# A clamp of the softplus moved from VectorE to GpSimd, its square and its sums to later states

## The chip, the cores and the metric

The kernel runs on the eight cores of one Trainium2 chip as one launch. Two cores share an image: both compute the scan layer of the whole image, and each then computes the attention layer for its half of the tokens. The time is that of the slowest core, in microseconds (us), from the device; lower is better.

## The reference, cut to what matters

The first layer is a group normalisation, a layer normalisation, an input projection to 2 x 768 channels, a convolution of four taps, and a selective scan with 16 states for each of 768 channels over 4096 tokens. The second layer is windowed attention. The change touches the step size `dt` of the scan alone:

```python
dt = jax.nn.softplus(jnp.einsum('blr,dr->bld', dt, dt_w) + dt_b)
def step(h, inp):
    dt_t, B_t, C_t, x_t = inp
    dA = jnp.exp(dt_t[:, :, None] * A[None])
    dBx = (dt_t * x_t)[:, :, None] * B_t[:, None, :]
    h = dA * h + dBx
    y_t = jnp.einsum('bdn,bn->bd', h, C_t)
    return (h, y_t)
```

## The kernel before

The tokens of an image are cut into 8 chunks of 512, the 768 channels into 6 tiles of 128. A pair of chunk i and tile d is called a **stage** here; there are 48, one after the other, and each runs over the 16 states n. All tiles are 128 partitions by 512 columns in 32-bit floats. Every engine has its own queue, written out by hand as the same triple loop (i, d, n); the engines meet through counting semaphores. The numbers at the top of the file (`SOFTPLUS_CLAMP_AT` and others) say behind which state's turn an extra step is written in an engine's queue.

For state n of a stage:

- ScalarE (ACT) writes the decay exp(dt*A) into one of four PSUM banks `p_da` (`decay`, L654), four states ahead of its use.
- GpSimd (POOL) writes dt*x*B for two states at a time into a ring of six tiles `dbx` (`times_b`, L1039, "pair product" below), up to five states ahead. It also multiplies five of the states by C (`times_c`, L1050), three states behind.
- VectorE (DVE) scans the state over the 512 tokens (`scan`, L883 into PSUM, L893 into the SBUF tile `h` for the states that GpSimd or TensorE take on) and multiplies eight states by C from PSUM (`times_c`, L903), one state behind.
- ScalarE copies the last column of each scan (`keep_state`, L672, and `keep_state_h`, L678). GpSimd's `times_c` of a state waits for that copy. Three states are multiplied by C on ScalarE (`times_ct`, L697, four instructions).
- TensorE (PE) transposes the products and adds them up in PSUM, and does the matmuls of the next chunk's projections and convolution (L1120, L1124) in slots between. The result of the stage before is multiplied by the gate on VectorE (`gate`, L839) behind state 5, once TensorE has finished it (L1212).

The softplus of the next stage is worked out in the midst of the current one. TensorE projects `dt` behind the gate (L1144); ScalarE takes Abs, Relu, Exp and Relu again (L619 to L626, behind state 5). VectorE clamps the exponential into `sp_small` (L858, one SBUF input, behind state 7). ScalarE takes Ln (L632) and, from `sp_small`, the Square (L634), behind state 7. VectorE makes three sums, each with two SBUF inputs (L864, L867, L871, behind state 9); the third completes `dt`. GpSimd then multiplies dt by x (`dt_x`, L1028), written behind the pair product of states 14 and 15, and goes on with `times_c` of state 12 and the pair products of the next stage.

What a step waits for: `dt_x` for the third sum; the Square for the clamp; the first sum for the Square; ScalarE's decays of the next stage for the third sum.

## Time and profile before

| | us |
|---|---|
| median of 3 runs | 1895.58 |
| lowest and highest | 1891.53, 1896.12 |
| span of the profiled execution, slowest core (1) | 1901.2 |
| spans of the eight cores | 1879.6 to 1901.2 |

The span runs from the first to the last instruction of a core in one profiled execution; it stands 0.3% above the median of the runs. The scans of core 1 run from 111.4 to 1698.6 us of it; before them lie loads, statistics and the first chunk's projections, behind them the attention layer. Shares of busy time in the page are averages over all of this. Within the scan, chunks 1 to 5 repeat each other to a tenth of a microsecond in every stage, so chunk 3 (chunks and tiles are counted from 0; 710.56 to 908.53, 197.97 us) stands for them. Busy times overlap slightly: an instruction's record reaches some 0.1 us into that of the next one.

### The profile page before, as it was taken

The numbers are of one execution on the slowest core, as the hardware profiler recorded it, in microseconds if no ns is written. First come the engines' busy times: TensorE is split into PE (matmuls) and PEld (weight loads), VectorE is DVE, ScalarE is ACT, GpSimd is POOL, SyncE is SP. The second block draws the span as 40 slices with busy tenths as digits, with TensorE's granted clock in tenths as the row PEclk, the third lists the DMA queues.
The fourth block names the chain that finished last, engine by engine and source line by source line (L and its number), as shares of the span: only waits on it lengthen the run. The fifth ranks groups of instructions, "written<-read, shape, count | busy, mean of one in ns | idle before, by whom it ended". The sixth has DMA issues, their size and how long they took to land. (4 is left out here: it accounts for less than half of the span.)

```text
span 1901.2 us, 23750 instructions; the slowest of 8 cores (1879.6 to 1901.2 us)
## 1 busy us (share of the span) xinstructions
PE 1506.3 (79%) x7312; PEld 938.4 (49%) x7312; DVE 1638.0 (86%) x1814; ACT 1237.9 (65%) x3011; POOL 1292.2 (68%) x697
## 2 busy tenths in 40 slices
PE   1969986888688868886888779886999766675996
PEld 0335544454445545454555445444555545554774
DVE  5368899999999899989999899989989989885665
ACT  1456887677767877687678867786677646643331
POOL 0057788788878778787887878787787868862000
PEclk9867898989898989899898989898888776678999
DMA  6170107011710152013400351026010612101011
GB/s 214 48 229 18 39 34 239 28 45 34 226 42 12 67 165 87 28 65 119 129 34 34 108 165 40 34 71 202 28 45 34 223 37 66 51 23 62 17 50 42
DMA packets 40893, 153.67 MB, mean 81 GB/s; under 512 B 6629, under 2 KB 6853, under 8 KB 34366
## 3 DMA queue, kind: packets, MB, share of 16 engines
q1 hardware_dynamic: 40190, 149.00, 24.5%
q0 software_dynamic: 576, 3.15, 0.5%
q8 instruction: 58, 0.95, 0.2%
q14 instruction: 69, 0.57, 0.1%
HBM read 114.64 MB, written 35.13 MB: 79 GB/s over the span
## 5 line engine op out<-in xcount | busy, mean ns | idle before, releaser
L1039 POOL TENSOR_TENSOR dbx<-u,bb 128x1024 f32<-128x1024 f32 x384 | 913.7, 2394 | 8.0 <-DVE h L893 6.7
L654 ACT ACTIVATE p_da<-dt,neg_a 128x512 f32<-128x512 f32 x768 | 529.5, 690 | 11.5 <-DVE dt L871 2.3
L893 DVE TENSOR_TENSOR_SCAN h<-p_da,state_h,dbx 128x512 f32<-128x512 f32 x384 | 485.0, 1269 | 40.3 <-ACT p_da L654 23.0
L1050 POOL TENSOR_TENSOR h<-h,cc 128x512 f32<-128x512 f32 x240 | 305.1, 1271 | 304.5 <-ACT state_h L678 234.5
L883 DVE TENSOR_TENSOR_SCAN p_da<-p_da,state_v,dbx 128x512 f32<-128x512 f32 x384 | 482.2, 1275 | 0.9 <-issue 0.9
L1196 PE MATMUL p_yt<-ident,hc_v 128*128 128x128 f32 x1536 | 266.3, 305 | 75.9 <-DVE hc_v L903 75.8
L1196 PEld LDWEIGHTS p_yt<-ident,hc_v 128*128 128x128 f32 x1536 | 212.7, 159 | 197.8 <-DVE hc_v L903 110.3
L1124 PE MATMUL p_g<-xs,win 128*128 128x512 f32 x576 | 294.8, 638 | 8.5 <-ACT xs L563 4.6
L672 ACT ACTIVATE state_v<-p_da 128x1 f32<-128x1 f32 x384 | 66.1, 172 | 306.6 <-DVE hc_v L903 306.4
L903 DVE TENSOR_TENSOR hc_v<-cc,p_da 128x512 f32<-128x512 f32 x384 | 252.7, 668 | 1.8 <-PE p_yt L1196 1.8
L1235 PE MATMUL p_yt<-ident,h 128*128 128x128 f32 x576 | 103.4, 310 | 133.7 <-ACT hct L697 116.7
L1120 PE MATMUL p_g<-xb,cdiag 128*128 128x512 f32 x336 | 192.7, 680 | 0.0
L1235 PEld LDWEIGHTS p_yt<-ident,h 128*128 128x128 f32 x576 | 73.8, 157 | 226.7 <-issue 168.2
L1196 PE MATMUL p_yt<-ident,h 128*128 128x128 f32 x960 | 169.9, 307 | 0.0
L697 ACT ACTIVATE hct<-p_yt,ct 128x128 f32<-128x128 f32 x576 | 163.1, 369 | 4.4 <-PE p_yt L1235 4.4
L1196 PEld LDWEIGHTS p_yt<-ident,h 128*128 128x128 f32 x960 | 132.1, 159 | 54.0 <-issue 46.5
L1124 PEld LDWEIGHTS p_g<-xs,win 128*128 128x128 f32 x576 | 105.7, 203 | 103.3 <-issue 88.6
L1156 PE MATMUL p_g<-yg,wout 128*128 128x512 f32 x288 | 142.7, 634 | 10.0 <-DVE xc L847 9.8
L1028 POOL TENSOR_TENSOR u<-dt,xj 128x512 f32<-128x512 f32 x48 | 60.7, 1265 | 112.4 <-DVE dt L871 112.4
L858 DVE TENSOR_SCALAR sp_small<-yt_s 128x512 f32<-128x512 f32 x48 | 79.9, 1665 | 23.9 <-ACT yt_s L622 23.5
L1156 PEld LDWEIGHTS p_g<-yg,wout 128*128 128x128 f32 x288 | 54.1, 202 | 66.4 <-issue 50.4
L839 DVE TENSOR_TENSOR yg<-zj,p_yt 128x512 f32<-128x512 f32 x49 | 33.5, 683 | 60.9 <-PE p_yt L1212 60.9
(166 smaller groups left out, 2028.6 us busy)
## 6 DMA issues: line engine op xcount, KB each, us to landing
bb<-bc_spill SPq DMA_DIRECT2D x32, 1024.0 KB, 13.0
cc<-bc_spill SPq DMA_DIRECT2D x16, 1024.0 KB, 9.7
xc_spill<-xc SPq DMA_DIRECT2D x24, 512.0 KB, 2.7
z_spill<-zt SPq DMA_DIRECT2D x24, 512.0 KB, 4.0
xj<-xc_spill SPq DMA_DIRECT2D x48, 256.0 KB, 4.1
zj<-z_spill SPq DMA_DIRECT2D x48, 256.0 KB, 2.6
xc<-in_x SPq DMA_DIRECT2D x9, 768.0 KB, 9.0
cc<-bc_spill SPq DMA_DIRECT2D x8, 768.0 KB, 11.1
```

The costliest lines, as they stand in the source:

```text
L654: nc.scalar.activation(p_da[n % RD][:], dt[:, d % 2, :], ACT.Exp, scale=neg_a[:, d, n:n + 1])\
L697: last = nc.scalar.activation(hct[:, k, b, :], p_yt[(d + 1) % 2][:, b * P:(b + 1) * P], ACT.Copy, scale=ct[:, i % 2, b, n:n + 1])
L883: nc.vector.tensor_tensor_scan(psum, psum, dbx[:, e % RB, :], state_v[:, d, k:k + 1], ALU.mult, ALU.add).then_inc(s_scan, 1)
L893: nc.vector.tensor_tensor_scan(h[:, k, :], psum, dbx[:, e % RB, :], state_h[:, d, k:k + 1], ALU.mult, ALU.add).then_inc(s_scan, 1)
L903: nc.vector.tensor_tensor(hc_v[:, (m * NDV + k) % RV, :], cc[:, BY_C.index(n), :], p_da[n % RD][:], ALU.mult)\
L1039: nc.gpsimd.tensor_tensor(dbx[:, (m * NS + n) % RB:(m * NS + n) % RB + PB, :], both, bb[:, n:n + PB, :], ALU.mult)\
L1050: nc.gpsimd.tensor_tensor(h[:, at, :], h[:, at, :], cc[:, BY_C.index(n), :], ALU.mult)\
L1120: last = nc.tensor.matmul(dst, cdiag[:, t, j, :], xb[:, t % 2, j:j + CH], start=j == 0, stop=j == TAPS - 1)
L1124: last = nc.tensor.matmul(dst, win[:, j, at:at + P], xs[:, j, :], start=j == 0, stop=j == NJ - 1)
L1156: last = nc.tensor.matmul(p_g[OUT_BANK[j]][:], wout[:, t, j, :], yg[:, t, :], start=t == 0, stop=t == ND - 1)
L1196: last = nc.tensor.matmul(p_yt[d % 2][:, b * P:(b + 1) * P], product[:, b * P:(b + 1) * P], ident[:], start=False, stop=n == LAST_ADDED, i ...
L1235: last = nc.tensor.matmul(p_yt[(d + 1) % 2][:, b * P:(b + 1) * P], h[:, BY_H.index(n), b * P:(b + 1) * P], ident[:], start=True, stop=True ...
```

## The change

Three things change. The clamp is made by GpSimd, behind its pair product of states 10 and 11, and is no longer in VectorE's queue. ScalarE's Ln and Square are written behind state 8 and not behind state 7. VectorE's three sums are written behind state 11 and not behind state 9. The clamp on GpSimd waits for the Exp and for the sums of the stage before; what waits for it, and all else, is as it was.

```diff
--- before.py
+++ after.py
@@ -81,7 +81,7 @@
 
 
 COPY_Y_AT, TURN_AT, GATE_AT = 1, 4, 5
-DT_AT, SOFTPLUS_EXP_AT, SOFTPLUS_CLAMP_AT, SOFTPLUS_LOG_AT, SOFTPLUS_SUM_AT, DT_X_AT = 5, 5, 7, 7, 9, 14
+DT_AT, SOFTPLUS_EXP_AT, SOFTPLUS_CLAMP_AT, SOFTPLUS_LOG_AT, SOFTPLUS_SUM_AT, DT_X_AT = 5, 5, 10, 8, 11, 14
 
 
 LOG_SPLIT = 2.0 ** -6
@@ -851,12 +851,6 @@
                 dve.wait_ge(s_res, i * NJ + j + 1 + C_RES)
                 nc.vector.bn_stats(stats[:, (i * NJ + j) * 6:(i * NJ + j) * 6 + 6], back[:, j, :]).then_inc(s_stat, 1)
 
-            def softplus_clamp(i, d):
-
-                m = i * ND + d
-                dve.wait_ge(s_sex, 3 * m + 2)
-                nc.vector.tensor_scalar(sp_small[:], sp_exp[:], LOG_SPLIT, None, ALU.min).then_inc(s_scl, 1)
-
             def softplus_sum(i, d):
 
                 m = i * ND + d
@@ -962,7 +956,6 @@
             for t in range(ND):
                 first_convolution(t)
 
-            softplus_clamp(0, 0)
             softplus_sum(0, 0)
             dve.wait_ge(s_prep, N_PREP)
             nc.vector.memset(state_v[:], 0.0).then_inc(s_prep, 1)
@@ -981,8 +974,6 @@
                         if n == GATE_AT:
                             gate(i, d)
                         after = (i, d + 1) if d < ND - 1 else (q, 0)
-                        if n == SOFTPLUS_CLAMP_AT and after[0] < NCH:
-                            softplus_clamp(*after)
                         if n == SOFTPLUS_SUM_AT and after[0] < NCH:
                             softplus_sum(*after)
                         g = d * NS + n
@@ -1050,6 +1041,14 @@
                 nc.gpsimd.tensor_tensor(h[:, at, :], h[:, at, :], cc[:, BY_C.index(n), :], ALU.mult)\
                     .then_inc(s_hcg, 1)
 
+            def softplus_clamp(i, d):
+
+                m = i * ND + d
+                pool.wait_ge(s_sex, 3 * m + 2)
+                pool.wait_ge(s_dt, m)
+                nc.gpsimd.tensor_scalar(sp_small[:], sp_exp[:], LOG_SPLIT, None, ALU.min).then_inc(s_scl, 1)
+
+            softplus_clamp(0, 0)
             dt_x(0, 0)
 
             def gather_own(g):
@@ -1072,6 +1071,8 @@
                             times_c(i, d, n - LAG)
                         if n < LAG and i + d > 0 and n - LAG + NS in BY_POOL:
                             times_c(*((i, d - 1) if d > 0 else (i - 1, ND - 1)), n - LAG + NS)
+                        if n == SOFTPLUS_CLAMP_AT and (d < ND - 1 or i + 1 < NCH):
+                            softplus_clamp(*((i, d + 1) if d < ND - 1 else (i + 1, 0)))
                         if n == DT_X_AT and (d < ND - 1 or i + 1 < NCH):
                             dt_x(*((i, d + 1) if d < ND - 1 else (i + 1, 0)))
```

VectorE's queue, the middle of a stage (states 6 to 11), before. L858 is the clamp, L864, L867 and L871 are the sums; the scans stand here as SCALAR_TENSOR_TENSOR:

```order
L883 SCALAR_TENSOR_TENSOR p_da<-p_da,state_v,dbx 128x512
L893 SCALAR_TENSOR_TENSOR h<-p_da,state_h,dbx 128x512
L903 TENSOR_TENSOR hc_v<-cc,p_da 128x512
L858 TENSOR_SCALAR sp_small<-yt_s 128x512
L883 SCALAR_TENSOR_TENSOR p_da<-p_da,state_v,dbx 128x512
L893 SCALAR_TENSOR_TENSOR h<-p_da,state_h,dbx 128x512
L903 TENSOR_TENSOR hc_v<-cc,p_da 128x512
L864 SCALAR_TENSOR_TENSOR sp_small<-yt_s,sp_small 128x512
L867 SCALAR_TENSOR_TENSOR sp_small<-u,log_split,sp_small 128x512
L871 TENSOR_TENSOR dt<-dt,sp_small 128x512
L883 SCALAR_TENSOR_TENSOR p_da<-p_da,state_v,dbx 128x512
L893 SCALAR_TENSOR_TENSOR h<-p_da,state_h,dbx 128x512
```

The same states after the change (lines are renumbered: L877 and L887 are the scans, L897 the product, L858, L861 and L865 the sums):

```order
L877 SCALAR_TENSOR_TENSOR p_da<-p_da,state_v,dbx 128x512
L887 SCALAR_TENSOR_TENSOR h<-p_da,state_h,dbx 128x512
L897 TENSOR_TENSOR hc_v<-cc,p_da 128x512
L877 SCALAR_TENSOR_TENSOR p_da<-p_da,state_v,dbx 128x512
L887 SCALAR_TENSOR_TENSOR h<-p_da,state_h,dbx 128x512
L897 TENSOR_TENSOR hc_v<-cc,p_da 128x512
L877 SCALAR_TENSOR_TENSOR p_da<-p_da,state_v,dbx 128x512
L887 SCALAR_TENSOR_TENSOR h<-p_da,state_h,dbx 128x512
L897 TENSOR_TENSOR hc_v<-cc,p_da 128x512
L858 SCALAR_TENSOR_TENSOR sp_small<-yt_s,sp_small 128x512
L861 SCALAR_TENSOR_TENSOR sp_small<-u,log_split,sp_small 128x512
L865 TENSOR_TENSOR dt<-dt,sp_small 128x512
```

The clamp has left, and the scans of states 10 and 11 and the product of state 10 now stand ahead of the sums.

GpSimd's queue from the pair product of states 8 and 9 to `times_c` of state 12, before (L1039 pair products, L1050 `times_c`, L1028 `dt_x`):

```order
L1050 TENSOR_TENSOR h<-h,cc 128x512
L1039 TENSOR_TENSOR dbx<-u,bb 128x1024 x2
L1050 TENSOR_TENSOR h<-h,cc 128x512
L1039 TENSOR_TENSOR dbx<-u,bb 128x1024
L1028 TENSOR_TENSOR u<-dt,xj 128x512
L1050 TENSOR_TENSOR h<-h,cc 128x512
```

After (L1030 pair products, L1041 `times_c`, L1049 the clamp, L1019 `dt_x`):

```order
L1041 TENSOR_TENSOR h<-h,cc 128x512
L1030 TENSOR_TENSOR dbx<-u,bb 128x1024
L1049 TENSOR_SCALAR sp_small<-yt_s 128x512
L1030 TENSOR_TENSOR dbx<-u,bb 128x1024
L1041 TENSOR_TENSOR h<-h,cc 128x512
L1030 TENSOR_TENSOR dbx<-u,bb 128x1024
L1019 TENSOR_TENSOR u<-dt,xj 128x512
L1041 TENSOR_TENSOR h<-h,cc 128x512
```

The clamp stands between the pair products of states 10 and 12; `times_c` of state 9, a pair product and `dt_x` follow it.

ScalarE's queue, from the state copy behind state 7 to the decay behind state 9, before (L632 Ln, L634 Square, L586 a copy for the next chunk):

```order
L678 ACTIVATE state_h<-h 128x1
L654 ACTIVATE p_da<-dt,neg_a 128x512
L632 ACTIVATE u<-u,past_split 128x512
L634 ACTIVATE yt_s<-sp_small,series_mid 128x512
L586 ACTIVATE xc<-p_g,cb 128x512
L672 ACTIVATE state_v<-p_da 128x1
L697 ACTIVATE hct<-p_yt,ct 128x128 x4
L654 ACTIVATE p_da<-dt,neg_a 128x512
L678 ACTIVATE state_h<-h 128x1
L654 ACTIVATE p_da<-dt,neg_a 128x512
```

After:

```order
L678 ACTIVATE state_h<-h 128x1
L654 ACTIVATE p_da<-dt,neg_a 128x512
L586 ACTIVATE xc<-p_g,cb 128x512
L672 ACTIVATE state_v<-p_da 128x1
L697 ACTIVATE hct<-p_yt,ct 128x128 x4
L654 ACTIVATE p_da<-dt,neg_a 128x512
L632 ACTIVATE u<-u,past_split 128x512
L634 ACTIVATE yt_s<-sp_small,series_mid 128x512
L678 ACTIVATE state_h<-h 128x1
L654 ACTIVATE p_da<-dt,neg_a 128x512
```

Ln and Square now stand between the decay that is written behind state 8 and the state copy of state 9; the copy for the next chunk (L586) comes ahead of them.

## Rows read from the trace of the kernel before

**Rows 1.** The page, part 1: each engine, busy us (share of the span), instructions.
```profile
PE 1506.3 (79%) x7312; PEld 938.4 (49%) x7312; DVE 1638.0 (86%) x1814; ACT 1237.9 (65%) x3011; POOL 1292.2 (68%) x697
```

**Rows 2.** Windows, tile sp_small on DVE, chunk 3, tiles 0 to 5: stage, length, busy.
```profile
710.56:744.09 33.53, 4.47 (x4) 0.92 0.37 124
744.09:776.22 32.13, 4.34 (x4) 0.95 0.12 41
776.22:809.16 32.94, 7.56 (x4) 0.88 0.06 17
809.16:841.50 32.34, 4.29 (x4) 0.96 0.15 50
841.50:873.90 32.40, 4.55 (x4) 1.00 0.14 49
873.90:908.53 34.63, 7.46 (x4) 0.83 0.66 194
```

**Rows 3.** Lines: line, engine, operation, count | busy us, mean ns | idle before.
```profile
L1039 POOL TENSOR_TENSOR dbx<-u,bb 128x1024 f32<-128x1024 f32 x384 | 913.7, 2394 | 8.0 <-DVE h L893 6.7 <-DMA bb<-bc_spill 1.3
...
L1050 POOL TENSOR_TENSOR h<-h,cc 128x512 f32<-128x512 f32 x240 | 305.1, 1271 | 304.5 <-ACT state_h L678 234.5 <-issue 43.2 <-DVE p_da L883 22.7
...
L858 DVE TENSOR_SCALAR sp_small<-yt_s 128x512 f32<-128x512 f32 x48 | 79.9, 1665 | 23.9 <-ACT yt_s L622 23.5
...
L634 ACT ACTIVATE yt_s<-sp_small,series_mid 128x512 f32<-128x512 f32 x48 | 34.0, 707 | 1.8 <-DVE sp_small L858 1.8
```

**Rows 4.** Lines of POOL by form: an operation with one input, 128 columns.
```profile
L214 POOL TENSOR_SCALAR_AFFINE_SELECT quarter<-quarter 128x128 f32<-128x128 f32 x1 | 0.5, 519 | 0.0
```

**Rows 5.** Waits: who <- whom, us in total, times, longest.
```profile
DVE sp_small L858 <- ACT yt_s L622: 23.5, 24, 13.2
```

**Rows 6.** Timeline of DVE, chunk 3, tile 3: start, us, instruction, [idle before].
```profile
827.00 1.28 DVE L883 TENSOR_TENSOR_SCAN p_da<-p_da,state_v,dbx 128x512 f32<-128x512 f32 x1
...
829.94 0.68 DVE L864 SCALAR_TENSOR_TENSOR sp_small<-yt_s,sp_small 128x512 f32<-128x512 f32 x1
...
832.05 1.28 DVE L883 TENSOR_TENSOR_SCAN p_da<-p_da,state_v,dbx 128x512 f32<-128x512 f32 x1
```

**Rows 7.** Timeline of ACT, tile 3.
```profile
830.05 0.17 ACT L672 ACTIVATE state_v<-p_da 128x1 f32<-128x1 f32 x1 [1.14 <-DVE hc_v L903]
...
831.75 0.21 ACT L678 ACTIVATE state_h<-h 128x1 f32<-128x1 f32 x1
```

**Rows 8.** Timeline of POOL, tile 3.
```profile
832.10 1.27 POOL L1050 TENSOR_TENSOR h<-h,cc 128x512 f32<-128x512 f32 x1 [2.80 <-ACT state_h L678]
```

**Rows 9.** Timeline of POOL, tile 2.
```profile
789.87 4.87 POOL L1039 TENSOR_TENSOR dbx<-u,bb 128x1024 f32<-128x1024 f32 x2
795.23 1.27 POOL L1050 TENSOR_TENSOR h<-h,cc 128x512 f32<-128x512 f32 x1 [0.49 <-ACT state_h L678]
796.46 2.79 POOL L1039 TENSOR_TENSOR dbx<-u,bb 128x1024 f32<-128x1024 f32 x1
```

**Rows 10.** Timeline of DVE, tile 2.
```profile
793.05 2.23 DVE L864 SCALAR_TENSOR_TENSOR sp_small<-yt_s,sp_small 128x512 f32<-128x512 f32 x1
795.32 1.72 DVE L867 SCALAR_TENSOR_TENSOR sp_small<-u,log_split,sp_small 128x512 f32<-128x512 f32 x1
797.08 2.72 DVE L871 TENSOR_TENSOR dt<-dt,sp_small 128x512 f32<-128x512 f32 x1
```

**Rows 11.** Timeline of PE, end of tile 2.
```profile
802.79 1.11 PE L1196 MATMUL p_yt<-ident,hc_v 128*128 128x128 f32 x4 [5.04 <-DVE hc_v L903]
```

**Rows 12.** Windows of PE: stretch, length, busy, granted clock.
```profile
1338.02:1372.89 34.87, 32.17 (x129) 0.80 0.11 39
801.50:811.70 10.20, 8.22 (x20) 0.50 0.01 2
```

**Rows 13.** Timeline of DVE, start of tile 2: the gate.
```profile
785.32 0.69 DVE L839 TENSOR_TENSOR yg<-zj,p_yt 128x512 f32<-128x512 f32 x1
```

## The prediction

> **What bounds the kernel now.** I read the page's busy shares first: VectorE is busy 1638.0 us, TensorE 1506.3, GpSimd 1292.2, ScalarE 1237.9 [rows 1]. Then the windows of the scan, stage by stage: a stage takes 32.1 to 34.6 us, and within it VectorE spends 4.3 to 7.6 us on the clamp and the three sums [rows 2]. VectorE sets the pace, so what counts is the time on VectorE from the start of the clamp to the end of the third sum, less the scans between.
>
> Those six numbers fall into two kinds, and this is the first thing to see. Tiles 0, 1, 3 and 4 spend 4.29 to 4.55, tiles 2 and 5 spend 7.56 and 7.46 [rows 2]. The timelines say why. In tile 3 the sums run from 829.94 to 832.05, 2.11 us for three [rows 6], and GpSimd stands still all that time: it waits 2.80 us for ScalarE's copy of state 9 and starts `times_c` at 832.10, just after the third sum [rows 8]. In tile 2 GpSimd is late and busy, and the same three sums take from 793.05 to 799.80 (797.08 + 2.72) [rows 10]. They alternate with GpSimd's products: the first sum ends at 795.28 when the pair product that ended at 794.74 is through; the second ends at 797.04, after `times_c` (795.23, 1.27 us); the third at 799.80, after a pair product that itself was stretched to 2.79 us [rows 9, 10]. A sum reads two SBUF tiles; it and a GpSimd product do not run at once. Whoever comes while the other runs has to wait, and after each sum GpSimd gets the next turn.
>
> The clamp is the same story with one input: mean 1665 ns [rows 3].
>
> **What the change removes.** The clamp on VectorE: in the run 79.9 us [rows 3] and the waits ahead of it, 23.5 us of which one is 13.2 [rows 3, 5]; the one long wait is in the first stage and stays, as the sums need the same exponential. For chunk 3 I take clamp and sums together: 32.68 us (the sum of the six) plus 1.3 for the waits (10.3 us over 48 stages, times six) = 34.0 us per chunk [rows 2, 5].
>
> **What it adds on GpSimd.** One product-like instruction with one input, 512 columns. No row shows it. Two inputs take 1.27 us for 512 columns and 2.39 for 1024 [rows 3], so 1.12 per 512 columns and 0.15 fixed; with half the reading, 0.71 is the lower end. The one-input select takes 0.52 for 128 columns [rows 4]; four times that less the fixed part, 0.15 + 4 x 0.37 = 1.6, is the upper end. I take 0.9, nearer the product, which is the simpler and nearer instruction. It has cover in tiles 0, 1, 3 and 4, where GpSimd waits for the state copy (2.80 us in tile 3 [rows 8]); if that cover is gone, it pushes the pair product behind it.
>
> By the Trainium skill's GPSIMD Engine Reference, Performance versus the Vector engine, a tight one-input loop over 512 elements takes 0.77 us; the sum would be 2 us lower for it. No row here shows it.
>
> **What it moves: the sums, out of GpSimd's hole.** This is the main term. Today ScalarE's queue from the product of state 8 is: copy at 830.05, `times_ct`, a decay, copy of state 9 at 831.75, 1.70 us later [rows 7]. GpSimd's `times_c` follows 0.35 after that copy (832.10) [rows 7, 8]. The change puts Ln and Square between the decay and that copy. They take 0.71 each by duration [rows 3] and 0.61 from start to start, so the Square ends 1.70 + 0.61 + 0.71 = 3.02 after the copy that began at 830.05, and `times_c` of state 9 can begin at 1.70 + 1.22 + 0.35 = 3.27. VectorE, with two scans and a product put ahead of the sums (2.94 us, 827.00 to 829.94 [rows 6]), would be at the first sum at -0.11 + 2.94 = 2.83 and waits for the Square until 3.10. So the first sum begins 0.2 us ahead of `times_c`: the hole has moved away from the sums, and GpSimd now has `times_c` of state 9 and a pair product due between them. The pattern of tile 2 must follow in every stage: sum, `times_c`, sum, pair product, sum.
>
> Its price: 0.27 wait, 0.68 first sum, and then from the end of the first sum to the end of the third what tile 2 shows, 799.80 - 795.28 = 4.52 [rows 10], less 0.05 overlap: 5.42 us, against 2.11 where the hole was. In tiles 0, 1, 3, 4: 21.7 us per chunk. In tiles 2 and 5 the sums were in that pattern already, with the wait for the pair product ahead of the first; this wait shrinks, as two scans now fill it. The pair products of tile 2 end at 794.74 [rows 9]; with 0.9 for the clamp at 795.6. VectorE is there at 793.05 + 2.94 - 1.2 (clamp and its wait) + 0.27 = 795.1, so some 0.2 to 0.5 is left: 5.6 us in each of the two, 11.2. Together 32.9 against 34.0: **1.1 us per chunk gained**, where the clamp alone would have given about 11.
>
> **TensorE after a long stall.** In tile 2 TensorE sat idle 5.04 us behind the sums [rows 11], and then had a granted clock of 0.50, the 1.2 GHz level, for 10.2 us (801.5 to 811.7) [rows 12]. Tile 4, with short sums and without such a hole, stayed at 1.00 [rows 2]. With the pattern in every stage, tiles 0, 1, 3 and 4 get the same hole at the same place. Where does a slow TensorE reach VectorE? At the gate. In tile 2 the gate now follows the scan without a gap [rows 13], so a transposed result that is late is paid in full. Where the granted clock was 0.80 throughout (chunk 6, tile 1), that stage took 34.87 us [rows 12] against 32.13 [rows 2]: 2.7 more. Ten microseconds at half speed delay 5 us of matmuls; some is absorbed in TensorE's gaps. Bounds per chunk: 0 (all absorbed) and 6 (two stages, 3 each). I take 3.4, a little over the middle: 1.4 in tile 1, which has some slack left, 2.0 in tile 2, and nothing in tiles 3 to 5, where ScalarE's own work leaves TensorE time.
>
> **Sum.** -1.1 + 3.4 = +2.3 us per chunk, for 47 of 48 stages or 7.8 chunks: +18 us on the span of 1901.2, which stands 0.3% above the median of 1895.58. On the median: **1914 us**, 1.0% slower.
>
> **Rivals.**
> (a) TensorE absorbs it: the pattern is there, the half clock costs nothing at the gate. -1.1 x 7.8 = -9: 1887. For it: the gate of tile 3 hides behind ScalarE, and TensorE has 20% idle time. With half of the absorbed time paid it is 1892 to 1900, no change. It ends on the fast side of my forecast, and decides from below 1 us at the two gates.
> (b) The sums are not interrupted: GpSimd's next product does not get in between two sums. Then they cost 2.4, but GpSimd comes late with `times_c`, pair product, `dt_x`, `times_c` and the first pair product of the next stage (1.24 + 2.33 + 1.24 + 1.24 + 2.33 = 8.4 us from [rows 3], start to start), while VectorE has four scans and three products, 6.5 us: 1.9 of wait. 4.3 instead of 34.0 / 6 = 5.7 gives -8 to -10 per chunk, near 1825. Against it: in rows 9 and 10 GpSimd got in both times.
> (c) The clamp on GpSimd is dear: at 1.6 us, 0.7 more in tiles 2 and 5, and 0.3 in two others that lose their cover: +2 per chunk, 1930; with the full TensorE price (6) 1934 without it.
>
> By the Trainium skill's Perfetto Trace Analysis, Optimizing Scalar/DVE Operations, moving work to GpSimd may pay where VectorE is saturated, but may not, since both share an SBUF read port. If only its first half held, the time of the clamp (11 per chunk) would come off whole: 1810; that is (b) and more. The trace is on the side of the second half.
>
> **How the numbers follow.** Forecast (1902 to 1926) 0.45; rival (a) with its middle ground (1880 to 1902) 0.33, split between faster and same; (b) 0.09; (c) and the full TensorE price 0.13. The range runs from 1882 to 1934: it leaves out (b) and the dearest of (c). A measurement of this kernel tells 0.3%, 5.7 us, from no change. Faster: 0.27, same 0.18, slower 0.55.
>
> **What would show it.** Right: in the changed kernel the second and third sums take about 1.8 and 2.7 us in all six tiles, softplus work on VectorE 5 to 5.7 us in each; GpSimd's product between sums stretched to over 2.7 us; the granted clock at 0.50 for some 10 us at the end of most stages; waits for the gate grown from L1212. Wrong: sums of 0.7 us in most stages (then b), or no growth of the waits ahead of the gate (then a). A clamp on GpSimd far from 0.9 us moves tiles 2 and 5 alone.

## The result and the profile after

| | before | after |
|---|---|---|
| median of the runs, us | 1895.85 (1891.53 to 1904.57, 4 runs) | 1915.40 (1913.81 to 1918.79, 4 runs) |
| span of the profiled execution, slowest core, us | 1901.2 (core 1) | 1912.1 (core 5) |
| chunk 3, us | 197.97 | 201.43 |
| granted clock of TensorE, mean of that core | 0.87 | 0.90 |

The changed kernel takes 1.0115 of the time before, 95% interval 1.0075 to 1.0155: slower by 1.1%. The granted clock is what TensorE was allowed, as a share of 2.4 GHz; the eight cores lie on two dies, cores 0 to 3 and 4 to 7. In some executions the cores of one die had a lower granted clock than the others and took longer; the ratios and the medians of undisturbed runs below leave those out, and chunk 3 of each experiment is read from a core with the higher clock.

The page of the changed kernel, part 1 (as [rows 1]):

```profile
PE 1465.1 (77%) x7312; PEld 916.6 (48%) x7312; DVE 1648.5 (86%) x1766; ACT 1241.8 (65%) x3011; POOL 1387.7 (73%) x745
```

TensorE is busy 41 us less than before with the same instructions: its granted clock was higher. That is no effect of the change alone, as the page of before is of a core of the die with the lower clock (die 0 at 0.875, die 1 at 0.893). VectorE is busy 10.5 us more though it has lost 48 clamps. Nothing here says why the kernel is slower. The windows of chunk 3 do (tile `sp_small` on VectorE, core 5; stage, length, busy, granted clock, DMA share, GB/s; as [rows 2], but the three sums alone):

```profile
716.04:750.31 34.27, 5.21 (x3) 0.89 0.41 141
750.31:785.18 34.87, 5.05 (x3) 0.95 0.11 38
785.18:816.61 31.43, 5.39 (x3) 0.95 0.06 17
816.61:849.71 33.10, 5.81 (x3) 0.95 0.14 49
849.71:884.39 34.68, 5.06 (x3) 0.90 0.13 46
884.39:917.47 33.08, 5.88 (x3) 0.80 0.64 191
```

Every stage now spends 5.05 to 5.88 us on the sums alone, where four of six spent 4.29 to 4.55 on clamp and sums together [rows 2]. Tiles 2 and 5, which had the bad pattern before, are the two that gained: 32.94 to 31.43 and 34.63 to 33.08. The other four lost 0.7 to 2.7 each. The lines (as [rows 3]; the sums of before had means of 1219, 1044 and 1281 ns):

```profile
L865 DVE TENSOR_TENSOR dt<-dt,sp_small 128x512 f32<-128x512 f32 x48 | 128.5, 2676 | 1.6
...
L861 DVE SCALAR_TENSOR_TENSOR sp_small<-u,log_split,sp_small 128x512 f32<-128x512 f32 x48 | 79.0, 1646 | 1.7
...
L1049 POOL TENSOR_SCALAR sp_small<-yt_s 128x512 f32<-128x512 f32 x48 | 71.3, 1485 | 97.5 <-ACT yt_s L622 93.5
...
L839 DVE TENSOR_TENSOR yg<-zj,p_yt 128x512 f32<-128x512 f32 x49 | 33.4, 683 | 60.1 <-PE p_yt L1213 60.0
```

L839 is the gate. The first sum takes 1011 ns in the mean and waits 27.7 us in all for the Square. The second and third sum take 1646 and 2676 ns in the mean, the clamp on GpSimd 1485. The timeline of tile 3, the stage that had the clean hole before (as [rows 6, 8]), VectorE first:

```profile
837.41 1.43 DVE L858 SCALAR_TENSOR_TENSOR sp_small<-yt_s,sp_small 128x512 f32<-128x512 f32 x1
838.88 1.64 DVE L861 SCALAR_TENSOR_TENSOR sp_small<-u,log_split,sp_small 128x512 f32<-128x512 f32 x1
840.56 2.73 DVE L865 TENSOR_TENSOR dt<-dt,sp_small 128x512 f32<-128x512 f32 x1
```
```profile
834.36 1.48 POOL L1049 TENSOR_SCALAR sp_small<-yt_s 128x512 f32<-128x512 f32 x1
835.92 2.38 POOL L1030 TENSOR_TENSOR dbx<-u,bb 128x1024 f32<-128x1024 f32 x1
838.25 1.73 POOL L1041 TENSOR_TENSOR h<-h,cc 128x512 f32<-128x512 f32 x1
839.94 2.80 POOL L1030 TENSOR_TENSOR dbx<-u,bb 128x1024 f32<-128x1024 f32 x1
```

The hole of 2.80 us is gone. GpSimd goes from the clamp through a pair product and `times_c` to the next pair product without a wait; the sums alternate with them, and each side delays the other (`times_c` 1.73 us, the pair product 2.80).

The waits of VectorE, chunk 3, before and then after (who <- whom, us in total, times, longest):

```profile
DVE yg L839 <- PE p_yt L1212: 5.2, 4, 2.1
...
DVE sp_small L858 <- ACT yt_s L622: 1.0, 3, 0.3
```
```profile
DVE yg L839 <- PE p_yt L1213: 7.7, 5, 2.3
...
DVE sp_small L858 <- ACT yt_s L634: 1.8, 4, 1.1
```

So chunk 3 is 3.46 us longer: 2.5 at the gate, and 0.3 of softplus work (33.9 before: 32.68 busy, 1.0 and 0.2 waiting; 34.2 after: 32.40 and 1.8). The waits of the scans for their decays did not change (3.1 in both). The rest, 0.7, I did not trace; VectorE's other instructions are busy 0.5 us more in all. The waits for the gate lie, tile by tile from 0 to 5: before 0, 0.59, 0, 2.10, 1.25, 1.27; after 0, 2.29, 0.69, 1.25, 2.16, 1.27.

How the chunk's loss is spread over its tiles depends on the core. On cores 0 and 2 of the changed kernel chunk 3 is as long as here (201.36 and 201.37), but tile 1 takes 35.8, tile 2 31.8 and tile 4 33.1, with gate waits of 2.48, 1.40 and 1.26 on core 0. The figures for one tile below are those of core 5 unless a core is named.

TensorE now stands still near the end of every stage, and not of tiles 2 and 5 alone. Its waits in chunk 3, after:

```profile
PE p_yt L1236 <- ACT hct L697: 27.4, 7, 7.3
```

The longest of each tile are 4.94 us in tile 1, 4.06 in tile 2, 3.76 in tile 3, 3.87 in tile 4 and 7.31 in tile 5; tile 0 has one of 4.86 for another line, L847. The waits lie behind the sums: in tile 1 ScalarE waits 3.54 us for the scan that follows the third sum, then makes the products that L1236 needs. On core 5 a low clock comes with each; on core 0 with each but that of tile 3. Tile 1, the stall on core 5 and the clock behind it, then the clock on core 0:

```profile
781.37 0.81 PE L1236 MATMUL p_yt<-ident,h 128*128 128x128 f32 x4 [4.94 <-ACT hct L697]
```
```profile
781.50:785.20 3.70, 3.70 (x11) 0.54 0.00 0
```
```profile
774.60:781.60 7.00, 5.01 (x13) 0.51 0.01 2
```

**From the chunk to the span.** The page's sum of waits at the gate did not grow at all: 60.9 before, 60.1 after (L839 above). Both are true, as the windows of VectorE over chunk 6 and over the first five stages of chunk 7 show, before (core 1) and after (core 5):

```profile
1304.50:1505.89 201.39, 180.04 (x188) 0.80 0.26 84
1505.89:1674.24 168.35, 154.44 (x153) 0.69 0.20 65
```
```profile
1320.24:1521.59 201.35, 186.07 (x181) 0.91 0.27 80
1521.59:1685.11 163.52, 153.12 (x147) 0.79 0.23 73
```

On core 1 before, chunks 1 to 5 were at 198.0 with a clock of 0.92, but chunk 6 fell to 0.80 and took 201.39, chunk 7 to 0.69. After, chunks 1 to 6 all take 201.4 at 0.91. Between these two cores the change costs 3.5 us in six chunks (0 to 5), nothing in chunk 6, and gains 4.8 in chunk 7: +15.9 over the scan. The span grew by 10.9 only, since the scan began 5.0 us earlier (106.41, 111.41 before; cores 4 to 7 of before began at 102.9 to 106.5, so that is no effect of the change).

Most of that mildness is core 1's and not the change's. On cores 4 to 7 of the same execution of before, chunk 6 took 196.6 to 198.1 at 0.89 to 0.92, where the changed kernel takes 201.4. Chunk 7 does gain there too, 2.8 to 4.2 us at nearly the same clock (0.77 or 0.78, then 0.79). The spans of that die, before and after:

```profile
die 1 (median of its cores): 1883.8 us, clock 0.893
```
```profile
die 1 (median of its cores): 1908.4 us, clock 0.897
```

With like clocks the change costs 24.6 us, 1.3%. The medians of the runs differ by less, 19.6, because the time is that of the slowest core, and in the profiled execution before, that core had lost time to a lower clock.

### The profile page after: what moved, and what is told of

Read it like the earlier page. It is cut to its first block and busy times, and to the rows that moved or that the text cites. A ratio compares the mean times of both kernels' runs of the same rounds, so it can differ in the third digit from the quotient of the medians.

```text
span 1912.1 us, 23798 instructions; the slowest of 8 cores (1907.1 to 1912.1 us)
## 1 busy us (share of the span) xinstructions
PE 1465.1 (77%) x7312; PEld 916.6 (48%) x7312; DVE 1648.5 (86%) x1766; ACT 1241.8 (65%) x3011; POOL 1387.7 (73%) x745
## 5 line engine op out<-in xcount | busy, mean ns | idle before, releaser
L1030 POOL TENSOR_TENSOR dbx<-u,bb 128x1024 f32<-128x1024 f32 x384 | 923.0, 2415 | 7.7 <-issue 2.1
L887 DVE TENSOR_TENSOR_SCAN h<-p_da,state_h,dbx 128x512 f32<-128x512 f32 x384 | 483.8, 1266 | 43.6 <-ACT p_da L654 22.9
L877 DVE TENSOR_TENSOR_SCAN p_da<-p_da,state_v,dbx 128x512 f32<-128x512 f32 x384 | 481.2, 1271 | 5.4 <-issue 3.5
L1041 POOL TENSOR_TENSOR h<-h,cc 128x512 f32<-128x512 f32 x240 | 321.4, 1339 | 202.6 <-ACT state_h L678 178.7
L1125 PE MATMUL p_g<-xs,win 128*128 128x512 f32 x576 | 283.2, 616 | 4.6 <-ACT xs L563 4.6
L1236 PE MATMUL p_yt<-ident,h 128*128 128x128 f32 x576 | 102.0, 306 | 231.2 <-ACT hct L697 224.1
L1197 PEld LDWEIGHTS p_yt<-ident,hc_v 128*128 128x128 f32 x1536 | 200.1, 152 | 125.8 <-issue 98.6
L1197 PE MATMUL p_yt<-ident,hc_v 128*128 128x128 f32 x1536 | 248.1, 290 | 11.4 <-DVE hc_v L897 11.4
L897 DVE TENSOR_TENSOR hc_v<-cc,p_da 128x512 f32<-128x512 f32 x384 | 250.8, 662 | 0.5 <-PE p_yt L1197 0.5
L1236 PEld LDWEIGHTS p_yt<-ident,h 128*128 128x128 f32 x576 | 74.2, 154 | 310.3 <-DVE p_da L877 238.6
L678 ACT ACTIVATE state_h<-h 128x1 f32<-128x1 f32 x384 | 74.9, 195 | 177.8 <-DVE h L887 177.6
L1157 PE MATMUL p_g<-yg,wout 128*128 128x512 f32 x288 | 155.6, 683 | 42.5 <-DVE xc L847 42.5
L1121 PE MATMUL p_g<-xb,cdiag 128*128 128x512 f32 x336 | 186.5, 659 | 0.0
L1049 POOL TENSOR_SCALAR sp_small<-yt_s 128x512 f32<-128x512 f32 x48 | 71.3, 1485 | 97.5 <-ACT yt_s L622 93.5
L865 DVE TENSOR_TENSOR dt<-dt,sp_small 128x512 f32<-128x512 f32 x48 | 128.5, 2676 | 1.6
L1157 PEld LDWEIGHTS p_g<-yg,wout 128*128 128x128 f32 x288 | 59.6, 222 | 105.6 <-issue 57.0
```

Source lines behind the costliest of these rows:

```text
L877: nc.vector.tensor_tensor_scan(psum, psum, dbx[:, e % RB, :], state_v[:, d, k:k + 1], ALU.mult, ALU.add).then_inc(s_scan, 1)
L887: nc.vector.tensor_tensor_scan(h[:, k, :], psum, dbx[:, e % RB, :], state_h[:, d, k:k + 1], ALU.mult, ALU.add).then_inc(s_scan, 1)
L897: nc.vector.tensor_tensor(hc_v[:, (m * NDV + k) % RV, :], cc[:, BY_C.index(n), :], p_da[n % RD][:], ALU.mult)\
L1030: nc.gpsimd.tensor_tensor(dbx[:, (m * NS + n) % RB:(m * NS + n) % RB + PB, :], both, bb[:, n:n + PB, :], ALU.mult)\
L1041: nc.gpsimd.tensor_tensor(h[:, at, :], h[:, at, :], cc[:, BY_C.index(n), :], ALU.mult)\
L1121: last = nc.tensor.matmul(dst, cdiag[:, t, j, :], xb[:, t % 2, j:j + CH], start=j == 0, stop=j == TAPS - 1)
```

## The experiments

The stage lengths of chunk 3, us:

| kernel | tile 0 | 1 | 2 | 3 | 4 | 5 | chunk | median of the undisturbed runs (how many of all), ratio to before |
|---|---|---|---|---|---|---|---|---|
| before | 33.53 | 32.13 | 32.94 | 32.34 | 32.40 | 34.63 | 198.0 | 1895.85 (4 of 4) |
| after | 34.27 | 34.87 | 31.43 | 33.10 | 34.68 | 33.08 | 201.4 | 1915.40 (4 of 4), 1.0115 |
| moves_alone | 35.01 | 35.50 | 33.89 | 33.20 | 35.57 | 33.22 | 206.4 | 1976.9 (2 of 4) |
| clamp_alone | 35.07 | 33.22 | 32.38 | 34.02 | 34.08 | 36.00 | 204.8 | 1973.54 (3 of 4), 1.0341 |
| after_no_clamp | 34.27 | 35.05 | 31.33 | 32.34 | 32.97 | 32.93 | 198.9 | 1911.16 (7 of 11), 1.0034 |
| pool_holds | 31.38 | 33.37 | 29.97 | 31.66 | 31.71 | 32.40 | 190.5 | 1848.0 (2 of 6) |
| residual_early | 33.65 | 33.16 | 31.52 | 33.10 | 33.14 | 33.40 | 198.0 | 1917.5 (6 of 10), 1.0085 |
| after_order | 35.58 | 34.69 | 32.00 | 33.07 | 33.12 | 33.72 | 202.2 | 1928.61 (1 of 4) |
| holds_residual | 33.18 | 32.32 | 30.47 | 31.66 | 31.71 | 31.62 | 191.0 | 1860.1 (2 of 5) |
| before_holds | 33.43 | 32.13 | 29.96 | 31.60 | 32.41 | 31.74 | 191.3 | 1857.26 (4 of 4), 0.9730 |
| clamp_psum | 33.61 | 30.59 | 30.73 | 32.36 | 31.47 | 32.34 | 191.1 | 1847.11 (3 of 4), 0.9734 |
| psum_holds | 32.88 | 30.78 | 29.77 | 31.44 | 32.53 | 31.58 | 189.0 | 1826.93 (4 of 4), 0.9609 |

A ratio is to the kernel before as it ran alongside; its median there was 1895.85, 1906.2, 1898.0 or 1900.1, so the times of the table stand less firmly beside each other than the ratios. Chunk 3 stands for a kernel to about a microsecond at best: in pool_holds, core 1, chunks 1 to 5 take 188.8 to 192.9.

### The halves of the change: moves_alone and clamp_alone

The kernel before with ScalarE's and VectorE's steps moved, the clamp left on VectorE:

```diff
-... SOFTPLUS_CLAMP_AT, SOFTPLUS_LOG_AT, SOFTPLUS_SUM_AT ... = 5, 5, 7, 7, 9, 14
+... SOFTPLUS_CLAMP_AT, SOFTPLUS_LOG_AT, SOFTPLUS_SUM_AT ... = 5, 5, 7, 8, 11, 14
```

> The moves without the offload: the clamp stays on VectorE behind state 7, Ln and Square are behind state 8, the three sums behind state 11. My theory (the sums leave GpSimd's hole and are interrupted by its products in every stage): VectorE pays the clamp again, some 11 us per chunk, and gets back the 2.4 us that GpSimd's clamp cost in tiles 2, 3 and 5; some 75 to 110 us over the kernel before, 1970 to 2005 us, second and third sums at 1.6 and 2.7 us as in the changed kernel. Rival (the loss of the changed kernel comes from the clamp on GpSimd): near the kernel before, 1890 to 1915.

Measured: 1979.1 and 1974.7 us in the two undisturbed runs (median of all four 2003.72, highest 2050.98), as expected; chunk 3 is 8.4 us longer than before. Its third and second sum (core 1):

```profile
L871 DVE TENSOR_TENSOR dt<-dt,sp_small 128x512 f32<-128x512 f32 x48 | 128.4, 2674 | 1.6
...
L867 DVE SCALAR_TENSOR_TENSOR sp_small<-u,log_split,sp_small 128x512 f32<-128x512 f32 x48 | 78.4, 1634 | 1.7
```

They have the means that they have in the changed kernel (1646 and 2676 ns), with the clamp still on VectorE. The moves alone make the pattern, in all six tiles.

The clamp on GpSimd alone, with Ln behind state 7 and the sums behind state 9:

```diff
-... = 5, 5, 10, 8, 11, 14
+... = 5, 5, 10, 7, 9, 14
```

> The offload without the moves: clamp on GpSimd between its pair products of states 10 and 12, Ln and Square behind state 7, sums behind state 9. My theory: the clamp (1.5 us) pushes the pair product of state 12 onto the sums, the first sum waits for it and the Square waits for the clamp; the time is set by GpSimd and lies above the kernel before, 1920 to 1960, estimate 1942. Rival (taking 11 us per chunk off VectorE pays if the sums stay where they were): 1810 to 1860.

Measured: 1974.01 us (1970.44 to 1987.77), ratio 1.0341 (1.0216 to 1.0466), above the expected range; chunk 3 is 6.8 us longer than before. Not all of the excess is the kernel's: in the profiled execution cores 4 to 7, at a clock of 0.89 to 0.91, have spans of 1940.1 to 1945.1, close to my 1942, and cores 0 to 3, at 0.85 to 0.86, of 1954.0 to 1971.8. What the loss is made of is who now waits for the clamp (core 5):

```profile
L858 DVE SCALAR_TENSOR_TENSOR sp_small<-yt_s,sp_small 128x512 f32<-128x512 f32 x48 | 102.0, 2125 | 106.9 <-ACT yt_s L634 106.9
...
L634 ACT ACTIVATE yt_s<-sp_small,series_mid 128x512 f32<-128x512 f32 x48 | 34.6, 721 | 61.5 <-POOL sp_small L1049 61.4
```

The Square waits 61.4 us for GpSimd's clamp, and the first sum 106.9 us for the Square, 2.2 per stage; then it meets the pair product and takes 2125 ns itself. So each half alone is dearer (+8.4, +6.8) than both together (+3.5). The moves buy the time that the clamp on GpSimd needs to come back, and they pay for it with the hole.

### The clamp's own price: after_no_clamp

The changed kernel without the clamp; the Square reads the exponential instead:

```diff
-                nc.scalar.activation(sp_exp[:], sp_small[:], ACT.Square, scale=SERIES_SCALE,
+                nc.scalar.activation(sp_exp[:], sp_exp[:], ACT.Square, scale=SERIES_SCALE,
...
-                nc.gpsimd.tensor_scalar(sp_small[:], sp_exp[:], LOG_SPLIT, None, ALU.min).then_inc(s_scl, 1)
+                pool.sem_inc(s_scl, 1)
```

> The changed kernel without the clamp at all (left out: the clamp; the Square reads the exponential and the sums read what lies in the tile). It prices GpSimd's clamp. My theory: it costs only where GpSimd has no idle time ahead of the sums, the wait of the first sum in tiles 2, 3 and 5, together about 1.9 us per chunk: 1898 to 1905. Rival (GpSimd is the bound, its 1.5 us counts in every stage): 1840 to 1850.

Measured: 1916.25 us over 11 runs (1903.13 to 2000.80), 1911.16 in the undisturbed seven, which is above the expected range; but the kernel before took 1906.2 alongside, and the ratio of 1.0034 (0.9987 to 1.0081) gives 1902 us on 1895.85, within it. The rival's 1840 to 1850 is refuted either way. Its tiles 3 and 4 (core 0, as the windows above):

```profile
799.13:831.47 32.34, 5.07 (x3) 1.00 0.15 50
831.47:864.44 32.97, 5.06 (x3) 0.93 0.14 48
```

Tile 3 shrinks by 0.76 us: its sums fall from 5.81 to 5.07, since the first no longer comes behind a late pair product. Tile 4 shrinks by 1.71 against core 5 of the changed kernel but by 0.15 against its core 0; more of this below. The clamp on GpSimd costs 2.5 us per chunk in all on cores 0 and 1, up to 3.2 by the medians of the stages of cores 0 and 2, and the second and third sum are as slow without it (1691 and 2594 ns in the mean on core 1). Even a free clamp would at best have brought the change back to the time before.

### The sums without interruption: pool_holds

The changed kernel; GpSimd waits for the third sum ahead of its `times_c` of state 9:

```diff
+                        if n == 12 and (d < ND - 1 or i + 1 < NCH):
+                            pool.wait_ge(s_dt, i * ND + d + 2)
```

> The changed kernel with one wait more: GpSimd does not begin times_c of state 9 before the third sum is done, so no product can come between the sums. My theory: the sums fall to 2.1 us in all tiles, 3 us less per stage on VectorE, but GpSimd is late with dt_x and the next pair product and gives 2 us of it back; 60 to 70 us below the changed kernel, about 1850. Rival (GpSimd's own work sets the pace, holding it back costs what it is held): 1915 to 1960.

Measured: 1853.1 and 1842.9 us in the two undisturbed runs, about the 1850 expected (median of all six 1885.86, highest 1902.05); chunk 3 is 190.5, 10.9 us below the changed kernel. Tile 2 (core 1), VectorE, then GpSimd:

```profile
765.72 1.53 DVE L858 SCALAR_TENSOR_TENSOR sp_small<-yt_s,sp_small 128x512 f32<-128x512 f32 x1
767.28 0.75 DVE L861 SCALAR_TENSOR_TENSOR sp_small<-u,log_split,sp_small 128x512 f32<-128x512 f32 x1
768.07 0.69 DVE L865 TENSOR_TENSOR dt<-dt,sp_small 128x512 f32<-128x512 f32 x1
```
```profile
768.84 1.26 POOL L1041 TENSOR_TENSOR h<-h,cc 128x512 f32<-128x512 f32 x1 [2.14 <-DVE dt L865]
```

The second and third sum take 0.75 and 0.69 us, in every tile. GpSimd stands 2.14 us, and its `times_c` and the pair product behind it are back at 1.26 and 2.35, without the stretch. Every step stands where the change put it, and the kernel is faster than before the change by 7.5 us per chunk. So the loss is the interruption of the sums, not their place.

### Why TensorE was late at the gate: residual_early, after_order, holds_residual

In tile 0 of the changed kernel TensorE stands behind the sums for the output projection, L1157 (core 5):

```profile
744.51 3.48 PE L1157 MATMUL p_g<-yg,wout 128*128 128x512 f32 x4 [4.86 <-DVE xc L847]
```

It waits 4.86 us for L847, the first residual of the output projection, which VectorE does at 743.79, behind the sums and the scans that follow them. The clock window 744.10:747.50 that follows was granted 0.51. This made a second explanation for tile 1's late gate beside the slow clock. The edit writes that residual ahead of the sums:

```diff
-OUT_AT, OUT_SLOTS, RESIDUAL_AT = (7, 12, 18), (3, 3, 1), (13, 17, 22)
+OUT_AT, OUT_SLOTS, RESIDUAL_AT = (7, 12, 18), (3, 3, 1), (10, 17, 22)
```

> The changed kernel with the first residual (VectorE) of tile 0 behind state 10 and not behind state 13, so ahead of the long sums; TensorE's second group of output matmuls waits for it. In the changed kernel the gate of tile 1 is waited for 2.3 us, before the change 0.6. Theory R: TensorE is late there because it stood waiting for that residual behind the sums (its wait for L847 grew from 9.8 to 42.5 us in the run); then the gate wait of tile 1 falls below 1 us and the chunk by 1.5 us or more: 10 to 20 us less than the changed kernel, 1895 to 1905. Theory C (my prediction's): the lower granted clock after the long stall delays it; then the gate wait stays near 2 us and the time within 5 us of the changed kernel.

Measured: 1917.5 us in the undisturbed runs (1922.28 over all ten), ratio 1.0085 (1.0039 to 1.0131) to before, where the change had 1.0115. The time falls into the range of theory C and not of R, but two of the profiled cores had a mean clock of 0.86, and the times alone do not part the theories. The trace does: tile 1's wait for the gate is 0.59 us as before the change (2.29 in the changed kernel), and chunk 3 takes 198.0, 3.4 less. The other six cores have spans of 1881.7 to 1897.5, against 1907.1 to 1912.1 of the changed kernel's cores. VectorE at tile 1's gate (core 1):

```profile
754.22 0.69 DVE L839 TENSOR_TENSOR yg<-zj,p_yt 128x512 f32<-128x512 f32 x1 [0.59 <-PE p_yt L1213]
```

The low clock did not go away with the stall, so it is the residual and not the clock that made this gate late. The same core, end of tile 0:

```profile
739.60:743.00 3.40, 3.40 (x10) 0.50 0.00 0
```

The kernel before had such a stretch there too (733.20 to 736.70, 0.51), with the same 0.59 us at the gate. A clock that is low for the whole stage is another matter: on core 2 of residual_early, at 0.78 in the mean of tile 1, the gate waited 2.21 us with the residual just as early, and chunk 3 took 204.3.

Tile 4 went from 34.68 to 33.14 in the same run, but cores 0 and 2 of the changed kernel have 33.1 there without the edit. The clock is what differs. The transposes ahead of tile 4's gate, L1213, in the changed kernel on core 5 and on core 0, each with the window of TensorE over them:

```profile
859.78 2.37 PE L1213 MATMUL p_yt<-ident,hct 128*128 128x128 f32 x12
```
```profile
859.78:862.15 2.37, 2.37 (x15) 0.59 0.49 145
```
```profile
855.29 1.47 PE L1213 MATMUL p_yt<-ident,hct 128*128 128x128 f32 x12
```
```profile
855.29:856.76 1.47, 1.47 (x15) 1.00 0.80 240
```

The same twelve matmuls, after the same wait of 2.4 us of the four ahead of them, take 2.37 us at a granted clock of 0.59 and 1.47 at 1.00. The gate behind them waits 2.16 and 1.26. These 0.9 us of tile 4 are the clock, and the first sum of tile 4, which hangs on that gate through the next projection, waits 1.1 instead of 0.3. Core 0 loses elsewhere what it saves here, by its longer stretch of low clock at the end of tile 1: its gate of tile 2 waits 1.40 us and not 0.69.

The second run of this group asks how the alternation works: Ln and Square behind ScalarE's copy of state 9 and not ahead of it, so that `times_c` may go first.

```diff
+                        if n == SOFTPLUS_LOG_AT + 1 and after[0] < NCH:
+                            softplus_log(*after)
...
-                        if n == SOFTPLUS_LOG_AT and after[0] < NCH:
-                            softplus_log(*after)
```

> The changed kernel, with ScalarE's Ln and Square written behind the state copy of state 9 and not ahead of it; nothing is left out. GpSimd's times_c of state 9 waits for that copy, so it can start 1.2 us earlier, while the Square ends 0.2 us later. If VectorE's sums and GpSimd's products take strict turns, times_c is through (or nearly so) when the first sum comes, one GpSimd product fewer lies among the three sums, and the third sum has nothing of GpSimd's against it, since dt_x waits for it: the sums from the start of the first to the end of the third take some 4.5 us and not 5.2, about 0.5 us less in most of the 48 stages: 1890 to 1900 us. Rival: the sums are slow for whatever runs beside them, and the second and third stay at 1.64 and 2.7 us: 1910 to 1920 us.

Measured: 1951.33 us (1928.61 to 1959.56), of which only the 1928.61 is undisturbed; chunk 3 202.2 (the chunks of this core lie at 200.6 or 202.2 by turns, those of the changed kernel at 201.4), no gain. Tile 1 (core 0), VectorE, then GpSimd:

```profile
768.35 0.72 DVE L858 SCALAR_TENSOR_TENSOR sp_small<-yt_s,sp_small 128x512 f32<-128x512 f32 x1 [0.24 <-ACT yt_s L634]
769.10 2.73 DVE L861 SCALAR_TENSOR_TENSOR sp_small<-u,log_split,sp_small 128x512 f32<-128x512 f32 x1
771.86 0.69 DVE L865 TENSOR_TENSOR dt<-dt,sp_small 128x512 f32<-128x512 f32 x1
```
```profile
767.23 1.28 POOL L1041 TENSOR_TENSOR h<-h,cc 128x512 f32<-128x512 f32 x1 [1.45 <-ACT state_h L678]
768.46 2.82 POOL L1030 TENSOR_TENSOR dbx<-u,bb 128x1024 f32<-128x1024 f32 x1
```

In tiles 0, 1 and 2 it went by turns as expected: `times_c` first, then only the pair product between the first sum and the second, which now takes 2.73 us, and the third 0.69. From first to third 4.2 us and not 5.2. In tiles 3 to 5 GpSimd comes from the clamp and a pair product without a hole, `times_c` still begins while the first sum runs, and the sums stay at 1.65 and 2.72. And what tiles 0 to 2 won was lost again: in tile 0 the first sum waits 2.57 us for the Square, which stands behind a product that waited 2.31 for TensorE. The turns are shown, the gain is refuted.

The third puts the hold and the early residual together:

> The changed kernel with two edits that were each run alone: GpSimd waits for the third sum ahead of its times_c of state 9, and VectorE's first residual of a tile is written behind state 10 and not 13. Nothing is left out. With the hold the sums are short (0.7 us), so the residual, written behind them, is no longer late: if the late residual was only the shadow of the long sums, moving it gives nothing beyond the hold, chunk 3 takes 190 to 191 us as with the hold alone, 1845 to 1860 us. If the residual's place had a cost of its own, another 2 to 3 us per chunk come off: chunk 3 in 187 to 188, 1825 to 1840 us.

Measured: 1855.7 and 1864.6 us in the two undisturbed runs (median of all five 1888.29); chunk 3 is 191.0, against 190.5 with the hold alone, and not the 187 to 188 of the rival. Once the sums are short, the residual's place is worth nothing that shows: it was late because of them.

### Towards a better kernel: before_holds, clamp_psum, psum_holds

The same hold in the kernel before (the same two lines):

> The kernel before with one wait more: GpSimd does not begin times_c of state 9 before the third sum is done. Nothing is offloaded or moved. In tiles 0, 1, 3 and 4 GpSimd was idle during the sums anyway; in tiles 2 and 5 its products came between them. My theory (the interruption is what costs): tiles 2 and 5 fall by about 3 us each, the others stay, about 45 us less than before: 1840 to 1865 against 1896. Rival (GpSimd's lateness is only moved): within 10 us of before.

Measured: 1857.26 us (1840.57 to 1858.00), ratio 0.9730 (0.9667 to 0.9793). Tiles 2 and 5, the two with interrupted sums [rows 2], lose 3.0 and 2.9 us, tile 3 behind one of them 0.7, tile 0 0.1; tiles 1 and 4 stay within 0.01. Beside pool_holds this also prices the change once nothing interrupts the sums: 190.5 with it, 191.3 without, a difference smaller than that among its chunks. Taking the clamp off VectorE, and the moves with it, then buys next to nothing.

The clamp's own contention, in the kernel before: ScalarE writes the exponential into a free PSUM bank (`p_yt`), VectorE clamps from there, one state later (behind state 8), and TensorE waits for the clamp before it fills the bank. Two places of the edit:

```diff
-                nc.scalar.activation(sp_exp[:], sp_exp[:], ACT.Exp, scale=-1.0).then_inc(s_sex, 1)
+                act.wait_ge(s_dtr, m + 1)
+                nc.scalar.activation(p_yt[d % 2][:], sp_exp[:], ACT.Exp, scale=-1.0).then_inc(s_sex, 1)
...
-                nc.vector.tensor_scalar(sp_small[:], sp_exp[:], LOG_SPLIT, None, ALU.min).then_inc(s_scl, 1)
+                nc.vector.tensor_scalar(sp_small[:], p_yt[d % 2][:], LOG_SPLIT, None, ALU.min).then_inc(s_scl, 1)
```

> The kernel before with ScalarE's exponential written to the PSUM bank of the projected dt instead of SBUF, and the clamp, still on VectorE, reading it there, one state later (behind state 8, as the two engines may not read the bank at once). The clamp then has no SBUF input beside its SBUF output. My theory (the clamp's 1.67 us are 0.6 of work and the rest waiting for GpSimd's products): its mean falls to about 0.67 us; VectorE gains about 1 us per stage but meets GpSimd's pair product of state 12 at the sums in some tiles, so 10 to 35 us less than before: 1860 to 1886. Rival (the clamp's time is its own): mean stays at 1.4 to 1.7 us, time within 5 us of before.

Measured: 1853.80 us (1845.00 to 1890.21), ratio 0.9734 (0.9663 to 0.9804), a little better than expected. The clamp over the run, then in tile 3 with GpSimd at the same time (core 1):

```profile
L859 DVE TENSOR_SCALAR sp_small<-p_yt 128x512 f32<-128x512 f32 x48 | 32.8, 683 | 13.5 <-ACT u L627 11.3
```
```profile
791.13 0.69 DVE L859 TENSOR_SCALAR sp_small<-p_yt 128x512 f32<-128x512 f32 x1
```
```profile
790.57 4.68 POOL L1040 TENSOR_TENSOR dbx<-u,bb 128x1024 f32<-128x1024 f32 x2
```

683 ns in the mean against 1665 [rows 3], and 0.67 to 0.69 in every tile. The later place is not the reason: in all six tiles of chunk 3 a pair product of GpSimd is under way when the clamp begins, and neither is stretched. TensorE's new wait for the clamp (45.4 us in all) is hidden: the gate waits 35.8 us, not 60.9.

Both together:

> Both of the last two: clamp from PSUM and GpSimd held back until the third sum. My theory: the two gains add up less what GpSimd then needs: 1825 to 1850. Rival (GpSimd becomes the bound as soon as it is held): no better than the one with the hold alone.

Measured: **1826.93 us** (1818.87 to 1836.33), ratio **0.9609** (0.9550 to 0.9668). The first sum (core 3):

```profile
L865 DVE SCALAR_TENSOR_TENSOR sp_small<-yt_s,sp_small 128x512 f32<-128x512 f32 x48 | 70.9, 1477 | 12.7 <-ACT yt_s L635 12.4
```

This kernel beats both: 88 us below the changed one by the medians. The third sum takes 692 ns and the clamp 683 in the mean. The first sum still takes 1477 ns in the mean, behind a pair product of GpSimd that is under way when it comes.

## Why the prediction came out as it did

The forecast was 1914 and the result 1915.4. That they lie 1.4 us apart is luck. The mechanism of the sums was right, and so was a TensorE that stalls behind them; but the cost per chunk was forecast too low (2.3, measured 3.46). The number fits all the same, because the slowest core before had lost time to a lower clock, which hid about as much.

**The pattern of the sums, -1.1 per chunk: mechanism right, size and sign off (+0.3).** Second and third sum at 1.6 to 1.8 and 2.7 us in all six tiles, `times_c` and the pair product stretched to 1.7 and 2.8 between them, as said; moves_alone shows that the moves make it, pool_holds that it is what costs. Priced at 5.42 and 5.6 us a stage (32.9), it came to 34.2 with its waits. Tile 3 has 5.81, since the dear clamp makes the pair product late, and tile 4 has 1.1 us of wait for a Square behind a late gate. That the clamp's removal brings next to nothing was right: the change takes 33.9 of clamp, sums and waits away from VectorE and puts 34.2 in its place.

**The clamp on GpSimd, taken as 0.9 us: mis-sized.** It takes 1.48, and 1.56 from its start to that of the next product (834.36 to 835.92), near the upper bound of 1.6. I had taken the two-input product as the nearer row; the one-input select, four times as long for four times the columns, was. It costs 2.5 to 3.2 us per chunk in all, where the prediction's rival (c) had 2 for it. The Trainium skill's GPSIMD Engine Reference, Performance versus the Vector engine, has 0.77 us as measured for a tight loop over 512 elements, which it calls the best case; this clamp took nearly twice that in every stage, and the measurement decides.

**TensorE after the stall, +3.4 per chunk: the sum near (+2.5), the path right in part.** The prediction wanted the hole of tile 2 in tiles 0, 1, 3 and 4 as well, and it came: 4.86, 4.94, 3.76 and 3.87 us. It wanted a granted clock of 0.50 for some 10 us behind it. The low clock came at the end of every stage, but for 3.4 to 3.8 us at a time on core 5 (0.51 to 0.54 in tiles 0 to 4) and for up to 7.0 on core 0 (there not in tile 3); only tile 5 had more (13 us on core 5). The step that failed is where this reaches VectorE. In tile 1 I had 1.4 by the clock; it was 1.7, but by the residual that waits behind the sums, for with that ahead of them the gate is as early as before the change although the clock still falls (residual_early). In tile 2 I had 2.0 by the clock; it was 0.7 on core 5 and 1.4 on core 0, longer where the low clock lasted longer, which speaks for the path that I had, though no run parts it from the rest. I had nothing in tiles 3 to 5, where it was -0.85, +0.9 and 0; the 0.9 of tile 4 is the clock, and cores 0 and 2 do not have it. What I did not see is that the sums' length reaches TensorE through any product of VectorE that is written behind them.

**Times 7.8 chunks: wrong for the last.** Chunk 3 stood for chunks 1 to 5. That these repeat each other to a tenth of a microsecond holds for core 1; on cores 4 to 7 some are up to 4 us off. Chunk 6 loses like the others on cores 4 to 7, chunk 7 gains about 3.5 us. Seven chunks at +3.46 less that gain would be 21 us; the scans of these four cores grew by 23 to 27, since some of their chunks before were shorter than 198.0, and their spans by 24.6. Against that my product of 18 was too small by a quarter. It agrees with the result because the slowest core of before, core 1, had a clock of 0.80 and 0.69 in its last two chunks and left only 15.9 of the loss to be seen on the scan.

**The rivals.** (a), that TensorE absorbs it: refuted in chunk 3 (gate 5.2 to 7.7), though the page's total of gate waits reads as if it were true. (b), sums not interrupted: refuted by the change itself. pool_holds makes it happen, at -7.5 per chunk against the -8 to -10 that I had worked out. (c), the dear clamp: the clamp was nearly as dear as there, and it is part of why the sums' term came out higher. The Trainium skill's Perfetto Trace Analysis, Optimizing Scalar/DVE Operations, says that an offload from VectorE to GpSimd might not help, as the two share an SBUF read port. The runs agree: the offload alone made chunk 3 longer by 6.8 us (clamp_alone, much of it waits for the clamp), and with the sums held clear of GpSimd, offload and moves together were worth 0.8 (190.5 against 191.3).

What stays open: why core 1 had a lower clock in chunks 6 and 7 before the change, why chunk 7 gains at the same clock, why the low clock lasts 3.5 us on one core and 7.0 on another, and how the time of residual_early stands to that of the changed kernel to better than half a per cent.

## What to carry to other kernels

Ask of a step that is moved what it is moved away from: three sums with two SBUF inputs cost 2.1 us where GpSimd happened to stand still, and 5.1 to 5.9 where it did not, and one semaphore wait on GpSimd around such a group was worth 2.7%. An operation that contends through SBUF can be freed by giving it its source in PSUM, if a bank is free. Check a representative chunk against the last ones, and the slowest core against the others, before multiplying, and look at TensorE's next input behind every stretch of VectorE that grows.

## What the runs showed of the hardware

- GpSimd's one-input clamp of 128x512 in 32 bits takes 1.48 us, more than its two-input product of the same shape (1.27 [rows 3]); a gap of some 0.08 us stands on either side of it.
- In every row read here VectorE's sums and GpSimd's products go by turns, and a sum waits for at most one product. With `times_c` moved ahead, the same two sums went from 1.65 and 2.71 us to 2.73 and 0.69 (after_order). By the Trainium skill's SBUF — State Buffer, SBUF: two separate sides, the two engines share a pair of ports as an exclusive lock for a whole instruction; the rows agree.
- The clamp on VectorE took 0.67 to 0.69 us from PSUM in all tiles, and 1665 ns in the mean from SBUF, though 0.53 where no product was under way when it began (tile 1 of moves_alone). By the Trainium skill's VectorE: DVE Perf Modes, Why PSUM operands drop a tier, a source in PSUM has one read port on VectorE, which costs it the faster mode. 0.68 against 0.53 us agrees with that, and the loss is small beside what a meeting with GpSimd's product costs.
- A group of twelve transposes took 1.47 us at a granted clock of 1.00 and 2.37 at 0.59, on two cores in one execution.
- On core 5 of the changed kernel TensorE was granted 0.51 to 0.54 for 3.4 to 3.8 us about the end of each stall of 3.8 to 4.9 us (tiles 0 to 4). On core 0 in the same execution the stretch was 7.0 us in tile 1 and absent in tile 3, and yet both chunks took 201.4 us.
